# Normed rows and probabilities stored from SP's queue between the weight chunks, later weights behind the first gather

**Profile.** How to read it: one execution, slowest core, us unless ns; L and a number is a source line. 1 busy time by engine, 2 the same in 40 slices (tenths; PEclk the granted TensorE clock), 3 DMA queues, 4 the chain that set the end, 5 groups by cost and what they waited for, 6 DMA issues and landing times.

```text
span 476.8 us, 9911 instructions
## 1 busy us (share of the span) xinstructions
PE 421.7 (88%) x3424; PEld 261.9 (55%) x3424; DVE 291.9 (61%) x1129; ACT 224.3 (47%) x599; POOL 135.8 (28%) x354
## 2 busy tenths in 40 slices
PE   3889589999997986989999899998979889999996
PEld 1335255566664544566666666666633546656655
DVE  6193124344347778899999999996749123444444
ACT  6330011111114757899999999997652011111110
POOL 2001333344300034354453444520000531443400
PEclk9999789999998996899999999999999989999999
DMA  8999357999979001986006000004021647999952
GB/s 261 368 385 377 132 204 268 391 345 335 335 197 129 0 1 64 366 300 90 3 1 88 4 2 2 1 3 154 30 89 34 213 153 245 342 351 340 350 177 88
DMA packets 27636, 86.01 MB, mean 180 GB/s; under 512 B 6723, under 2 KB 16580, under 8 KB 23492
## 3 DMA queue, kind: packets, MB, share of 16 engines
q1 hardware_dynamic: 20288, 78.03, 50.0%
q0 software_dynamic: 2560, 4.21, 3.0%
q10 hardware_dynamic: 4740, 3.15, 2.1%
HBM read 80.92 MB, written 4.46 MB: 179 GB/s over the span
## 4 chain that ended last, share of the span: by engine, by line
PE 57%; DVE 18%; ACT 15%; DMA 7%; issue 2%; DVEq 0%; POOLq 0%; ACTq 0%
PE bank L812 12%; PE bank L781 10%; DMA rows<-xn 5%; ACT scratch L988 5%; DVE scratch L1078 4%; ACT scratch L986 4%; PE bank L798 4%; PE bank L801 4%; PE bank L723 4%; PE bank L714 3%; DVE scratch L1076 3%; PE bank L1187 3%; PE bank L770 3%; PE bank L289 2%; PE bank L1175 2%; ACT at_probsT L978 2%
## 5 line engine op out<-in xcount | busy, mean ns | idle before, releaser
L1175 PE MATMUL bank<-ident,scratch 128*128 128x128 f32 x384 | 67.7, 288 | 16.4 <-ACT at_probsT L978 12.4
L485 POOL DMA_INDIRECT ff_xg<-rows,ff_gather_index x32 | 32.1, 1004 | 166.1 <-PE bank L770 80.0
L812 PE MATMUL bank<-ff_y,ff_select 128*128 128x256 f32 x512 | 75.1, 291 | 0.0
L558 ACT ACTIVATE ff_y<-bank,ff_slot_weight 128x256 fp32r<-128x256 f32 x32 | 15.2, 474 | 115.0 <-PE bank L801 115.0
L812 PEld LDWEIGHTS bank<-ff_y,ff_select 128*128 128x128 f32 x512 | 64.6, 190 | 2.3 <-issue 1.1
L988 ACT ACTIVATE scratch<-scratch,at_neg_max 128x256 f32<-128x256 f32 x128 | 63.4, 496 | 0.0
L1175 PEld LDWEIGHTS bank<-ident,scratch 128*128 128x128 f32 x384 | 40.6, 143 | 38.2 <-ACT scratch L988 16.9
L1078 DVE CUSTOM_DVE_ANT_0 scratch<-bank,spare,at_neg_offset 128x256 f32<-128x256 f32 x128 | 61.2, 478 | 0.1
L664 DVE TENSOR_TENSOR ff_h<-bank,ff_gsilu 128x176 f32<-128x176 f32 x32 | 10.9, 341 | 71.2 <-ACT ff_gsilu L550 71.2
L986 ACT ACTIVATE scratch<-scratch,at_neg_max 128x128 f32<-128x128 f32 x128 | 50.3, 393 | 7.5 <-DVE at_neg_max L1078 4.3
L1076 DVE CUSTOM_DVE_ANT_0 scratch<-bank,spare,at_neg_offset 128x128 f32<-128x128 f32 x128 | 44.2, 346 | 11.2 <-PE bank L1164 11.2
(11 more groups left out here) (142 smaller groups left out, 683.2 us busy)
## 6 DMA issues: line engine op xcount, KB each, us to landing
w_gu<-in_w_gu SPq DMA_DIRECT2D x24, 1408.0 KB, 13.1
w_lo<-in_w_lo SPq DMA_DIRECT2D x24, 512.0 KB, 13.5
spare<-in_w_gu SPq DMA_DIRECT2D x4, 1408.0 KB, 11.5
scratch<-in_w_gu SPq DMA_DIRECT2D x4, 1408.0 KB, 10.6
w_hi<-in_w_hi SPq DMA_DIRECT2D x24, 192.0 KB, 15.4
spare<-bias_rows_dram SPq DMA_DIRECT2D x32, 128.0 KB, 5.2
spare<-in_w_lo SPq DMA_DIRECT2D x4, 512.0 KB, 12.5
rows<-xn ACTq DMA_DIRECT2D x2, 1024.0 KB, 15.0
```

Source lines behind the costliest of these rows:

```text
L812: ins = pe.matmul(sums(t), select[:, n % 2, t * P:t * P + P], y[:, n % 2, part, :], start=False, stop=(n == NC - 1), skip_group_check=True)
L1175: ins = pe.transpose(probs_banks[a][:, j * P:j * P + P], work[:, (2 * p + a) % 8, j * P:j * P + P], m.ident[:, :])
```

**Starting point.**

| what | value |
|---|---|
| median of three runs | 477.27 us (476.0 to 477.66) |
| the profiled execution: its time, its span | 478.8 us, 476.8 us |
| busy: PE, DVE, ACT, POOL | 421.7, 291.9, 224.3, 135.8 us |
| chain that ended last | PE 57%, DVE 18%, ACT 15%, DMA 7%, issue 2% |
| DMA | 86.01 MB, mean 180 GB/s |
| SP's and ACT's queues, time of their packets as a share of 16 engines | 50.0%, 2.1% |

**Reference program.**

```python
x = x + 0.5 * ffn(layernorm(x))      # 64 experts, top 6, capacity 32, SwiGLU width 176, plus a shared SwiGLU of width 352
x = x + attention(layernorm(x))      # rope, causal, banded learned bias, softmax with an offset
x = x + 0.5 * ffn(layernorm(x))

def moe(x):                          # x: [1024, 256]
    scores = softmax(x @ gate_w.T)                   # 64 experts
    topk_w, topk_i = top_k(scores, 6)
    buf[e, slot] = x[token]                          # the first 32 tokens of each expert
    y = (silu(buf @ w_gate) * (buf @ w_up)) @ w_down
    return sum over the token's experts of y[e, slot] * topk_w
```

**Change tried.** Both stores are issued by SP instead of ACT. In the first stage SP loads chunk 0, waits for the normed rows, stores them, loads chunks 1 to 4, waits for the probabilities, stores them, waits for the first gather, and loads chunk 5. In the second it is the same with chunk 4 alone ahead of the store. The rope tables, the offset and the bias come behind chunk 5, and the attention's weights behind chunk 10. ACT issues the stores of the zero rows ahead of its norm instead of behind it.

```diff
@@ SP's queue
                 sp.dma_start(m.sh_down[0:SH[2], 2, :], w.sw_down[2 * P:IS, :]).then_inc(small_loaded, 16)
+                load_expert_chunk(sp, w, m.slots[0], weights_loaded[0], 0)
+            else:
+                sp.wait_ge(*spare_free)
+                load_expert_chunk(sp, w, slots[4], weights_loaded[4], 4)
+            sp.wait_ge(s.xn_ready, NT)
+            sp.dma_start(row_tiles, m.xn[:, :, :]).then_inc(rows_stored, 16)
+            if first:
+                for n in range(1, KEPT + 1):
+                    load_expert_chunk(sp, w, slots[n], weights_loaded[n], n)
+            sp.wait_ge(probs_ready, 1)
+            sp.dma_start(probs_tiles, probs[:, :, :]).then_inc(probs_stored, 16)
+            sp.wait_ge(gathered[0], 16)
+            load_expert_chunk(sp, w, slots[5], weights_loaded[5], 5)
+            if first:
                 sp.dma_start(m.rope_cos[:, :, :, :].rearrange("p t q c -> p (t q c)"), w.rope_cos)\
...
                 sp.wait_ge(rows_masked, 2)
                 sp.dma_start(m.bias_rows[:, P:2 * P], w.bias_reversed).then_inc(rows_loaded, 16)
-                first_chunks(sp, w, m, weights_loaded)
-            if last:
-                sp.wait_ge(*spare_free)
-            load_expert_chunk(sp, w, slots[4], weights_loaded[4], 4)
-            sp.wait_ge(slots_psum, 1)
-            load_expert_chunk(sp, w, slots[5], weights_loaded[5], 5)
-            if first:
-                w_qkv, w_o = attention_weights(m)
-                sp.dma_start(w_qkv, w.w_qkv.rearrange("(c p) n -> p c n", p=P)).then_inc(attention_loaded, 16)
-                sp.dma_start(w_o, w.w_o.rearrange("(c p) n -> p c n", p=P)).then_inc(attention_loaded, 16)
 
             for n in range(RING, NC):
...
+                if first and n == RING + 4:
+                    w_qkv, w_o = attention_weights(m)
+                    sp.dma_start(w_qkv, w.w_qkv.rearrange("(c p) n -> p c n", p=P)).then_inc(attention_loaded, 16)
+                    sp.dma_start(w_o, w.w_o.rearrange("(c p) n -> p c n", p=P)).then_inc(attention_loaded, 16)
@@ ACT's queue
-                norm_tiles_scalar(act, m, s)
                 act.wait_ge(zeros_ready, 2)
                 act.dma_start(w.rows[T:T + 1, :], m.zeros[0:1, :]).then_inc(zero_row_stored, 16)
...
+                norm_tiles_scalar(act, m, s)
-            act.wait_ge(s.xn_ready, NT)
-            act.dma_start(row_tiles, m.xn[:, :, :]).then_inc(rows_stored, 16)
...
             for k in range(5):
                 shared_silu(k)
-                if k == 2:
-                    act.wait_ge(probs_ready, 1)
-                    act.dma_start(probs_tiles, probs[:, :, :]).then_inc(probs_stored, 16)
```

More of the change, by code:

```diff
@@ L515, in _ @@
                     act.dma_start(m.x[:, t, :], x_tiles[t]).then_inc(x_loaded[t], 16)
-                norm_tiles_scalar(act, m, s)
                 act.wait_ge(zeros_ready, 2)
                 act.dma_start(w.rows[T:T + 1, :], m.zeros[0:1, :]).then_inc(zero_row_stored, 16)
-                act.dma_start(w.probs[T * E:(T + 1) * E, :].rearrange("(a e) o -> a (e o)", a=1), m.zeros[0:1, 0:E]).then_inc(zero_row_stored, 16)
-            act.wait_ge(s.xn_ready, NT)
-            act.dma_start(row_tiles, m.xn[:, :, :]).then_inc(rows_stored, 16)
+                act.dma_start(w.probs[T * E:(T + 1) * E, :].rearrange("(a e) o -> a (e o)", a=1), m.zeros[0:1, 0:E])\
+                   .then_inc(zero_row_stored, 16)
+                norm_tiles_scalar(act, m, s)
             for half in range(2):
```

**Effect.** Run time went down by 1.1%.

The change made the kernel 1.1% faster: 472.63 us (median of 19 runs, 469.28 to 476.45) against 477.29 us for the kernel before (19 runs, 472.58 to 479.64); ratio 0.9892, 95% interval 0.9870 to 0.9914. The profiled execution of the changed kernel was the longest of its 19 runs (476.45 us, span 474.5 us); its attention, from the first sum behind the first feed-forward to the first turns of the second, took 196.7 instead of 194.5 us, so only its first feed-forward stage is compared here closely.

What follows compares the result with a forecast made beforehand. It took the first feed-forward stage as bound by the rows' store ahead of the gather. 3.7 us from earlier matmuls plus 1.9 us from quicker ones, less 1.1 us of TensorE waiting, net 4.5 us: 472.8 us, range 469.8 to 475.6.

Steps and rivals of the forecast that it cites:

- About 5 us of waiting hang on the store alone: First feed-forward: indices were ready at 39.0 us, so only the normed rows' store delays the first gather, about 5 us.
- the one that the forecast named: First feed-forward after the change: VectorE takes the rows only behind its shared product, 48.34 + 0.69 us.
- The store near 20 us, the gather at 43 to 46 us: First feed-forward: landing times expected for the normed rows' store behind one chunk and for the gather started at 39 us.
- First matmuls 3.7 us earlier: First feed-forward: first expert matmuls start at about 49.5 instead of 53.15 us, a gain of 3.7 us.
- Clock, 1.9 us for quicker matmuls behind a shorter pause: First expert matmuls and those behind them: a pause shorter than 4 us keeps TensorE quick, worth another 1.9 us.
- Give-back, 1.1 us for the attention's weights in the chunk stream: End of first feed-forward: 1 MB costs the stream 3.3 us against 2.2 us of slack; TensorE waits about 1.1 us.
- The second feed-forward: Second feed-forward stage: no weight stream runs beside its store, so no gain was expected there.

**Why the prediction was nearly exact, and where it was not.**

The forecast was 472.8 us, the measured median 472.63 us. That they lie so close is in part luck: two of its terms were too small by about half, with opposite signs, and one of its claims, that the wait hung on the store alone, was wrong.

The main cause of the gain is that TensorE no longer stands still for the first gather. Before, it finished the shared matmuls at 47.7 us and waited 4.2 us for the rows, which came in at 51.8 us; after, the rows were in by 46.0 us, and the first expert matmuls start at 49.90 instead of 53.15 us. The 3.25 us are half of the gain: the pause had also lowered TensorE's clock, and the work from there to the eleventh chunk takes 57.5 instead of 60.9 us. So that chunk starts 6.65 us earlier. The attention's weights in the chunk stream take 2.2 us of it back, and the stage ends 4.46 us earlier, near the 4.66 us between the medians.

- **"About 5 us of waiting hang on the store alone": wrong.** With the store left on ACT's queue and only chunk 5 and the transfers after it made to wait for the first gather, the store landed at 44.7 us, as late as before, and the kernel still took 471.27 us. The gather itself fell from 6.58 to 2.97 us without other traffic beside it, and TensorE's wait for the rows from 4.2 to 1.9 us; counted from the moment when the index was cast, the first expert matmuls came 2.6 us earlier, against 3.7 us with the whole change. With only the store moved, the gather started at 39.9 instead of 45.3 us, met that traffic, took some 7.3 us and was still in time: 472.53 us. So either part alone takes away the wait or most of it. With the early store the bound is the one that the forecast named, the shared product on VectorE that ends near 49 us; with the traffic held back it is still the gather. The forecast took one of two causes for the only one.
- **The store near 20 us, the gather at 43 to 46 us: right.** It was 19.4 us, and by 46.0 us. The rows were complete near 12.5 us, not before 10 us, and SP issued the store at 12.7 us; nothing hung on that.
- **First matmuls 3.7 us earlier: 3.25 us,** since the router's chain ahead of the index ran 0.48 us later in the profiled execution.
- **Clock, 1.9 us for quicker matmuls behind a shorter pause: mis-sized, 3.4 us.** In the kernel before, the granted clock was 0.50, the lower of TensorE's two levels (1.2 and 2.4 GHz), in two dips and not in one. The first, up to about 57 us, cost 1.75 us in the first expert matmuls (2.60 instead of 1.41 us), the next turn (0.62 instead of 0.37) and the shared matmuls behind it (3.76 instead of 3.45): about what the forecast had. The second, from 64 to 67 us, cost another 1.63 us: chunk 1's matmuls (1.91 instead of 1.34 us), the next turn (0.62 instead of 0.37) and the second half of the shared down matmuls (6.01 instead of 5.20). It came behind a gap of 1.5 us in which TensorE waits for the hidden rows, a gap that the kernel after has as well, without a dip. That the pause caused both is shown: with four unused matmuls in the pause of the kernel before, and its gather as late as ever, the clock was 1.00 throughout, and the work from the first expert matmuls to chunk 10 took 57.5 us. With only chunk 5 held back, a wait of 1.9 us was left: the first dip was gone (1.42 us for the first expert matmuls), one behind the gap stayed (2.05 us for those of chunk 1), and the same work took 59.2 us. The Trainium skill, "TensorE: Matmul & The Clock Gate", section "HAM oscillation — how this bites in real kernels", tells of a kernel in which each wait for a transfer drops the clock, so that the next matmuls start at the lower level; this trace agrees for the wait of 4.2 us, with 2.60 us for matmuls that take 1.34 us otherwise.
- **Give-back, 1.1 us for the attention's weights in the chunk stream: mis-sized, 2.2 us.** The mechanism was right, the slack was misread. The forecast set 2.2 us of slack against 3.3 us of added transfer, with the last chunk landing at 137.2 us: it counted the 23.1 us from the issue of the chunk's first piece. They are SP's wait after the issue of the last piece, so the chunk landed near 138.6 us and was wanted at 139.37 us: 0.8 us of slack. Then 3.3 less 0.8 us is 2.5 us, near the 2.2 us measured. Three chunks were late, not the last alone, with 0.29, 1.07 and 0.55 us of waiting. With the attention's weights put back into the gap behind chunk 5 the waits came to 0.29 us, with them loaded twice to 5.82 us, and then the whole gain was gone (477.92 us).
- **The second feed-forward: right.** From its first turns to the end it took 135.5 us before and after. With the first stage's store alone moved, which leaves the second stage as it was, it took 134.0 us, so 1.5 us there also come and go between executions.

Why the store took 25.6 us on ACT's queue is argued, not shown. The transfers of the kernel before from 36 to 52 us (queue: packets, MB, share of 16 engines; q1 is SP's, q10 ACT's):

```profile
q1 hardware_dynamic: 1127, 4.71, 78.0%
q10 hardware_dynamic: 1276, 0.57, 13.4%
```

Both queues moved about as many packets, but SP's were 4.2 KB on average and ACT's 0.45 KB, so ACT's moved an eighth of the bytes; its packets here are those of the rows and, behind them, of the probabilities. The Trainium skill, "DMA: Bandwidth & Descriptors", section "Queues, rings and completion order", says that a DMA engine takes turns between its queues packet by packet, with which these rows agree. The same page, section "Issuing engines are not separate DMA queues", holds that issuing from several engines saves only issue time; here 1 MB took 25.6 us to land from the second queue beside the weights, and 6.7 us between two chunks of the first. That does not show that the queue itself made the difference: the store was also issued 6.1 us earlier (12.69 instead of 18.83 us) and ahead of four chunks instead of beside them. No run put it on ACT's queue as early, and none changed the size of the packets.

**What to carry to other kernels.**

When an engine waits for a short transfer on the chain, look both at when it can start and at what runs beside it: here either of the two took the wait away or most of it, by one line in the second case. Count a pause of TensorE with the slow work behind it, which was here as long as the time saved on the first matmuls. A load moved out of the way costs where it lands: put it into a gap, not into a stream whose last piece arrives 0.8 us before it is wanted.

**What the runs showed of the hardware that was not expected.**

- The same gather of 128 rows took 2.97 us without other traffic, and 6.58 us (as before) or some 7.3 us (with the store alone moved) beside a chunk and the attention's weights.
- With chunk 5 and the transfers behind it held back until the first gather, the store on ACT's queue, beside chunks 1 to 4, landed no earlier (44.73 against 44.38 us).
- A pause of 4.2 us on TensorE cost 3.4 us more in the matmuls after it, in two dips of the clock to 0.50: one up to about 57 us, one from 64 to 67 us, with 1.00 from 58 to 62 us between them. After a pause of 1.9 us (with chunk 5 held back) only one dip was left, 9 us behind it (0.57 from 58 to 62 us).
- Four unused matmuls in the pause gave those 3.4 us back in the trace (57.5 instead of 60.9 us from the first expert matmuls to chunk 10). In the time it is not resolved: 475.47 us, ratio 0.9962, interval 0.9922 to 1.0002, which just includes no change.
